# Expert tiles of a mixture-of-experts layer: down products one tile later, the row copy ahead of the gate chain, another order of tiles

### What does this kernel compute?

```python
cap = int(LOAD * K * max(1, T / E))          # K = 2, T = 512, E = 16: 64 rows per expert and batch
expert_inputs = ...                          # (E, B * cap, C): each expert's rows, C = 512
gg = jnp.einsum('enc,ech->enh', expert_inputs, w_gate)   # up products, h = 256
h = jnp.einsum('enc,ech->enh', expert_inputs, w_fc)
h = jax.nn.silu(gg) * h
o = jnp.einsum('enh,ehc->enc', h, w_proj)                # down products
y = sum over the two chosen experts of top_k_probs * o[row]
```

### What was edited?

On TensorE and ScalarE the down products of tile x - 2, in place of x - 1, now follow the up products of tile x and the turn of tile x + 1. On VectorE the copy of tile x - 1 now stands in front of the silu of tile x; before, the silu of tile x + 1 stood between the copies of tiles x - 1 and x. The first batch's fourth tile moves from seventh to fourth place. SyncE issues the gate and fc weights that replace a tile's as soon as that tile's up products are done, and the proj weights after its down products; before, all three were issued after the down products.

```diff
-TILES = ((0, 0), (0, 1), (0, 2), (1, 0), (1, 1), (1, 2), (0, 3), (1, 3), (0, 4), (1, 4), (0, 5), (0, 6), (0, 7), (1, 5),
+TILES = ((0, 0), (0, 1), (0, 2), (0, 3), (1, 0), (1, 1), (1, 2), (1, 3), (0, 4), (1, 4), (0, 5), (0, 6), (0, 7), (1, 5),
          (1, 6), (1, 7))
@@ SyncE @@
-            def expert_load(x):
+            def expert_load(x, lo=0, hi=3):
                 gate_fc, proj = weights(x)
-                for w, n in ((gate_fc[:, 0], "gate"), (gate_fc[:, 1], "fc"), (proj, "proj")):
+                for w, n in ((gate_fc[:, 0], "gate"), (gate_fc[:, 1], "fc"), (proj, "proj"))[lo:hi]:
                     e.dma_start(w, A[n][x].rearrange("(k p) n -> p k n", p=128)).then_inc(S[LOADED[x % NW]], 16)
...
-            for x, (b, p) in enumerate(TILES):
+            for i in range(18):
+                if i in FOLLOWS:
+                    e.wait_ge(S["up"], i + 1)
+                    for n in range(2):
+                        expert_load(2 * FOLLOWS[i] + n, 0, 2)
+                x = i - 2
+                if x < 0:
+                    continue
+                b, p = TILES[x]
                 e.wait_ge(S["oe"], x + 1)
                 e.dma_start(obuf[b][128 * p:128 * p + 128, :], oe[:, x % 2, :]).then_inc(S[f"os{x % 2}"], 16)
                 if x in FOLLOWS:
                     e.wait_ge(S["dn"], x + 1)
                     for n in range(2):
-                        expert_load(2 * FOLLOWS[x] + n)
+                        expert_load(2 * FOLLOWS[x] + n, 2, 3)
@@ TensorE @@
                 e_back(x - 1)
                 if x < 15:
                     e_turn(x + 1)
-                e_down(x - 1)
+                if x > 1:
+                    e_down(x - 2)
+            e_down(14)
             e_back(15)
             e_down(15)
@@ ScalarE @@
             e_up(0)
-            e_up(1)
             for x in range(1, 16):
-                if x > 1:
-                    e_up(x)
+                e_up(x)
                 if x < 15:
                     e_turn(x + 1)
-                e_down(x - 1)
+                if x > 1:
+                    e_down(x - 2)
+            e_down(14)
             e_down(15)
@@ VectorE @@
             hidden(0)
-            hidden(1)
             for x in range(1, 16):
                 turned_hidden(x - 1)
-                if x < 15:
-                    hidden(x + 1)
+                hidden(x)
             turned_hidden(15)
```

### What does the profiler show before the change?

One profiled execution on the slowest core, in us unless ns is written; L12 is line 12 of the kernel. 1 busy time (PEld: TensorE's weight loads), 2 busy tenths in 40 slices (PEclk: granted clock), 3 DMA queues, 4 the chain that ended last, 5 costly groups with the idle time before them and its releaser, 6 DMA issues.

```text
span 2046.6 us, 30965 instructions
## 1 busy us (share of the span) xinstructions
PE 1922.4 (94%) x11684; PEld 746.2 (36%) x11684; DVE 1712.4 (84%) x1527; ACT 1468.8 (72%) x1671; POOL 45.1 (2%) x57
## 2 busy tenths in 40 slices
PE   7999999999999999999999999999989899987774
PEld 3333333333333333333333333333324455562221
DVE  5799999999999999789999999999975778774333
ACT  2588888888888888788888888888874655541110
POOL 2000000000000000000000000000000000021003
PEclk9999999999999999999999999999999899998787
DMA  7333333333323333223333233333220000084624
GB/s 246 105 99 98 88 98 98 103 99 104 103 78 83 93 94 104 77 78 93 87 89 98 78 83 88 88 93 89 72 103 22 1 1 1 1 279 149 205 87 144
DMA packets 113353, 194.57 MB, mean 95 GB/s; under 512 B 10288, under 2 KB 64560, under 8 KB 113200
## 3 DMA queue, kind: packets, MB, share of 16 engines
q1 hardware_dynamic: 110640, 184.12, 30.8%
q0 software_dynamic: 2560, 8.39, 1.2%
HBM read 109.63 MB, written 50.33 MB: 78 GB/s over the span
## 4 chain that ended last, share of the span: by engine, by line
PE 85%; DVE 9%; issue 3%; ACT 3%; DMA 1%; POOL 0%; POOLq 0%; DVEq 0%; ACTq 0%; SPq 0%
PE ps L1170 23%; PE ps L1412 22%; PE ps L1078 12%; PE ps L1081 12%; PE ps L1197 3%; PE ps L1219 3%; PE ps L1256 2%; PE ps L1251 1%; DVE sg L2169 1%; PE ps L1104 1%; PE ps L1154 1%; PE ps L1295 1%; PE ps L1265 1%; DVE dacc L1817 1%; ACT pt L1669 1%
## 5 line engine op out<-in xcount | busy, mean ns | idle before, releaser
L1669 ACT ACTIVATE pt<-ps,bias 128x1024 f32<-128x1024 f32 x1024 | 1108.7, 1114 | 212.3 <-PE ps L1412 211.3
L1817 DVE TENSOR_TENSOR dacc<-dacc,pt 128x2048 f32<-128x2048 f32 x496 | 1134.8, 2288 | 59.9 <-ACT pt L1669 35.9
L1412 PE MATMUL ps<-qst,kst 128*128 128x512 f16 x2048 | 611.3, 381 | 7.9 <-ACT pt L1669 7.8
L1170 PE MATMUL ps<-pt,vt 128*32 128x512 f32 x4096 | 493.4, 598 | 0.0
L1412 PEld LDWEIGHTS ps<-qst,kst 128*128 128x128 f16 x2048 | 178.2, 98 | 413.8 <-ACT pt L1669 123.3
L1078 PE MATMUL ps<-wsm 128*128 128x512 f16 x1152 | 312.0, 381 | 10.9 <-DVE wsm L1775 10.9
L1081 PE MATMUL ps<-wsm 128*128 128x512 f16 x1152 | 310.8, 380 | 2.4 <-ACT vt L1497 2.4
L1170 PEld LDWEIGHTS ps<-pt,vt 128*32 128x32 f32 x4096 | 106.7, 109 | 262.8 <-issue 241.3
L1078 PEld LDWEIGHTS ps<-wsm 128*128 128x128 f16 x1152 | 112.9, 98 | 150.4 <-DVE wsm L1775 10.9
L1081 PEld LDWEIGHTS ps<-wsm 128*128 128x128 f16 x1152 | 112.6, 98 | 140.7 <-issue 3.1
L1760 DVE SCALAR_TENSOR_TENSOR wsm<-ps,wsm 128x512 f16<-128x512 f32 x128 | 87.8, 686 | 27.1 <-ACT wsm L1493 27.1
(11 more groups left out here) (220 smaller groups left out, 1248.2 us busy)
## 6 DMA issues: line engine op xcount, KB each, us to landing
kst<-kscr SPq DMA_DIRECT2D x132, 256.0 KB, 3.4
kscr<-wsm SPq DMA_DIRECT2D x128, 256.0 KB, 3.5
kst<-kst SPq DMA_DIRECT2D x124, 256.0 KB, 3.4
wsm<-in_ctx SPq DMA_DIRECT2D x32, 768.0 KB, 5.1
wx<-in_gate SPq DMA_DIRECT2D x10, 512.0 KB, 6.9
wx<-in_fc SPq DMA_DIRECT2D x10, 512.0 KB, 7.9
wx<-in_proj SPq DMA_DIRECT2D x10, 512.0 KB, 8.6
qst<-qscr SPq DMA_DIRECT2D x32, 128.0 KB, 3.0
```

What stands on the lines that cost most here:

```text
L1170: p = e.matmul(ps[32 * h:32 * h + 32, 4 + n % 2, :], vt[:, kb % 2, ch, c:c + 32], pt[:, (2 * i + h // 2) % 6, h % 2, :], start=ch == 0, st ...
L1412: p = e.matmul(ps[:, 2 * half + h2, :], kst[:, kb % 2, h, ch * 128:ch * 128 + 128], qst[:, h, :], start=True, stop=True)
L1669: e.activation(pt[:, (2 * i + half) % 6], ps[:, 2 * half:2 * half + 2, :], ACT.Exp, bias=bias[:, 4 * kb + ch:4 * kb + ch + 1], scale=SCORE ...
L1817: e.tensor_tensor(own_heads, own_heads, probs, ALU.add).then_inc(S["add"], 1)
```

### How fast was the old version?

| | before |
|---|---|
| median of 3 runs | 2048.01 us (2047.73 to 2048.94) |
| profiled execution | 2048.31 us |
| its span | 2046.6 us |
| TensorE, matmul (PE) busy | 1922.4 us, 94% |
| VectorE (DVE) busy | 1712.4 us, 84% |
| ScalarE (ACT) busy | 1468.8 us, 72% |
| GpSimd (POOL) busy | 45.1 us, 2% |
| mean granted TensorE clock | 0.974 |

### Faster or slower?

Faster: a run takes 3.2% less time than it did.

The changed kernel took 1981.39 us (median of 4 runs, 1980.32 to 1982.29) against 2047.87 us before: a ratio of 0.9676, 95% interval 0.9659 to 0.9693, or 66.5 us less. The profiled execution's span went from 2046.6 to 1979.0 us.

The account below looks back on a forecast made before the run. The prediction took a loop of dependences, not an engine, to bound the last tenth of the kernel; 66 us from thirteen tiles, about 3 at the end and some 4 at the start gave about 73 us less: 1975 us, range 1968 to 1990.

Parts of the forecast that it names:

- The stretch is bound by a loop of dependences, not by an engine.: Last tenth of the kernel, sixteen expert tiles: no engine is the limit, a loop of dependences takes 11.2 us a tile.
- The pause costs clock too.: TensorE's 3.0 us idle before the down products: granted clock 0.84, eight down matmuls take 3.55 us, at the 1.2 GHz level.
- 6.1 us a tile, 66 us for thirteen.: Expert tiles: up 3.46, down 1.73, transposes about 0.9 make 6.1 us in place of 11.2; thirteen tiles save 66 us.
- up to 10 us for the weights of experts 8 to 15: Expert tiles: an allowance of up to 10 us for the later experts' weights, as a limit on the gain.
- the halved time and the queue: Weights of experts 8 to 15: wanted in half the time, while row stores queue behind gate and fc loads issued first.
- 3 us from the last down products.: End of the expert tiles: the last down products' chain after the last up shortens by about 3 us more.
- 4 us at the start of the stretch.: Start of the expert tiles: some 4 us saved, as the first down is taken out from in front of the third up.
- The strongest way to slower: tiles wait for loads and stores.: Expert tiles wait for weight loads and stores, TensorE stays at its lower level: 11.5 us a tile, near 2053 us; slower 0.02.

### Why was the prediction right?

The main cause of the 66.5 us, first. In the kernel before, VectorE worked through the silu of the next tile, about 3 us, before it copied the turned rows that the down products waited for, so TensorE paused 3.0 us in each of some thirteen tiles, and each pause made its clock fall. A tile took 11.2 us, and takes 6.11 us now. The copy ahead of the silu is enough to remove the pause: with VectorE's order alone changed the kernel took 1976.2 us, against 2046.5 before and 1981.4 with the whole change.

The forecast was 1975 us, 1968 to 1990, and the time 1981.4. Point by point:

- *The stretch is bound by a loop of dependences, not by an engine.* Right. In the changed kernel a tile's transposes, down and up products follow one another without a gap, 0.37 + 0.44 + 1.87 + 3.43 us.
- *The pause costs clock too.* Right, and shown by itself: with the loop left as it was and the pause filled by matmuls whose results nobody reads, a tile took 9.22 us, the clock was granted in full, and the kernel took 2020.3 us, 26.2 less. Of the 5.1 us that a tile gains, 2.0 are clock.
- *6.1 us a tile, 66 us for thirteen.* The tile was right, at 6.11: of its terms the up products took 3.43 us for 3.46, the down products 1.87 for 1.73 and the transposes 0.81 for 0.9. The thirteen tiles came to 59.7 us. The step that was mis-sized is "up to 10 us for the weights of experts 8 to 15", which was left out of the sum and was 6.8: the ninth tile's up products waited 4.4 us and then, at the low clock, took 5.88 us in place of 3.43. The reason is narrower than the halved time and the queue that the forecast named. The load that they waited for was proj, which they don't read; it was asked for 16 us after gate and fc of the same experts and counts on the same semaphore. With a semaphore of its own for proj the wait was gone and the kernel took 1975.8 us (1975.2 to 1979.8, against 1980.3 to 1982.3).
- *3 us from the last down products.* They came, and most of them went again. ScalarE began to copy the last tile's results out 10.1 us after the last up products, and begins after 7.0 us now. But the last store takes 3.89 us to land in place of 2.04, since the first batch's gathers now run beside it, and to the end of the kernel only 1.0 us is left. With VectorE's order alone, at nearly the same pace, the gathers were over in time and the store took 2.03 us: it is the tile of distance that moves the two together. Where the first batch ended a tile sooner, the store took 2.03 us too, in each of three profiles.
- *4 us at the start of the stretch.* 4.2 us by the trace. Another 2.7 us of the profiles' difference of 67.6 were there before the experts began. That is luck and not the change: over the profiles of all kernels tried, the first tile's hidden values were ready anywhere from 1854.7 to 1858.5 us. Without it the traces show 64.9 us where the forecast's sum is 73.
- *The strongest way to slower: tiles wait for loads and stores.* The kind of wait was right, and the clock did fall behind it (granted 0.61), but in one tile in place of all.

What the forecast didn't see: that TensorE's and ScalarE's part is not needed. Down products a tile later free the weights' room a tile later, and with tiles of 6.1 us the loads come late. With all three engines' orders but the old tiles and loads the kernel took 1986.5 us, 10.2 more than with VectorE's order alone; in their traces 5.9 us of that lie between the fourth and the last tile and 2.1 in the last store. The sooner gate and fc loads give most of it back: without them the changed kernel took 1989.9 us. With the first batch's fourth tile back in its old place the wait of 4.4 us was gone too, since the load is then asked for a tile sooner, and yet the kernel took 1979.8 us, within the spread of the runs: what the swap is worth stays open. So the change as a whole is about 5 us behind its smallest part.

### What carries over to other kernels?

Where an engine runs two tiles' steps in turn, look for a short copy that others wait for behind a long step that nobody waits for yet; changing these two was worth 3.5% here. A later consumer is no free remedy: it holds its operands longer, and what is loaded over them is asked for later. And give each load the semaphore of the product that reads it, since a wait costs a fast engine twice, once in itself and once in clock.

### What was not expected of the hardware?

A pause of 2.05 us with another of 0.69 us close behind was followed by low clock in most executions and not in all: in two profiles of the same kernel the up products after it took 5.26 and 3.65 us. Of nine profiles with these two pauses it was 5.00 to 6.64 us in eight and 3.65 us in one, which is as much as the difference between some of these kernels; differences of 3 us here need medians side by side.

A load can be late on a queue that is asked for much. The proj load that the ninth tile waited for took 8.6 us from issue to landing, with the DMA engines full at 356 to 384 GB/s and four gate and fc loads of the same size issued just ahead of it. The Trainium skill (DMA: Bandwidth & Descriptors, "Queues, rings and completion order") says that each DMA engine takes a ring's descriptors in order; the trace agrees in so far as proj, at 1899.4 us, landed behind the last of the four, which was issued at 1888.0 and took 8.0 us.
